# In-degrees from a 261st column of the first edge loop, and counts added on VectorE in a similarity stage

### What is the reference?

```python
# layer 0: attention over edges, softmax by destination
m     = segment_max(score, dst);  ex = exp(score - m[dst])
agg   = segment_sum(ex / segment_sum(ex, dst)[dst] * msg, dst)
# layer 1: normalised convolution
h     = x @ W
deg   = segment_sum(ones, dst)
r     = where(deg > 0, rsqrt(maximum(deg, 1)), 0)
out   = segment_sum(h[src] * (r[src] * r[dst])[:, None], dst)
# layer 2: similarity layer (row = src, col = dst)
h     = x @ W.T + b
alpha = tanh(sum(h[row] * h[col], axis=1))
out   = segment_sum(h[col] * alpha[:, None], row)
deg   = clip(segment_sum(ones, row), 1, None)
out   = 0.1 * h + 0.9 * out / deg[:, None]
```

### What does the change do?

The weighted rows of layer 0's edge loop get one more element, set to 1.0 once, and the product takes 261 columns; VectorE adds the last one to a degree tile that stays in SBUF. The reading of the table in `l1g_deg` goes. In the similarity stage VectorE adds the 25 count tiles of a column tile (a sum over the innermost axis of a rearranged view), and one product with ones takes the place of 25.

```diff
@@ gcn, stage l1g_deg
-            @block.sync
-            def _(sp):
-                load_table(sp, rows, cnt, loaded, freed)
...
-                def degree(it, k, slot):
-                    dve.wait_ge(loaded[slot], k * 16 + 16)
-                    nc.vector.tensor_reduce(deg[:, ds(it, 1)], cnt[:, slot], AX_X, ALU.add).then_inc(freed, 1)
...
-                nc.vector.tensor_scalar(root[:], deg[:], 1.0, None, ALU.max).then_inc(deg_ready, 1)
+                nc.vector.tensor_scalar(root[:], R.deg[:], 1.0, None, ALU.max).then_inc(deg_ready, 1)
+                ch.link(nc.vector.tensor_scalar(some[:], R.deg[:], 0.0, None, ALU.is_gt))
                 dve.wait_ge(root_ready, 1)
                 ch.link(nc.vector.reciprocal(root[:], root[:]))
-                ch.link(nc.vector.tensor_scalar(deg[:], deg[:], 0.0, None, ALU.is_gt))
-                ch.link(nc.vector.tensor_tensor(R.dis[:], root[:], deg[:], ALU.mult))
+                ch.link(nc.vector.tensor_tensor(R.dis[:], root[:], some[:], ALU.mult))
@@ similarity_gnn, tensor
-                    for i in range(T):
-                        ins = nc.tensor.matmul(po[:, b, D:D + 1], cnt[:, b, i, :], R.ones[:, 0:1], start=(i == 0),
-                                               stop=(i == T - 1))
-                    ins.then_inc(out_ready, 1)
+                    pe.wait_ge(count_ready, jt + 1)
+                    nc.tensor.matmul(po[:, b, D:D + 1], counted[:, b], R.ones[:, 0:1], start=True, stop=True
+                                     ).then_inc(out_ready, 1)
@@ similarity_gnn, vector, behind the last weights of a tile
+                    nc.vector.tensor_reduce(counted[:, b], cnt[:, b].rearrange("p t n -> p n t"), AX_X, ALU.add
+                                            ).then_inc(count_ready, 1)
@@ hgt_edges
-    TAIL_W = 16
+    ONE = HGT_W
+    CODE = HGT_W + 4
+    TAIL_W = 20
...
-        Z = 2 * HGT_W
+        Z = 2 * CODE
...
-                nc.gpsimd.memset(Gt[:, :, :, HGT_W:HGT_W + TAIL_W], 0.0).then_inc(cleared, 1)
+                nc.gpsimd.memset(Gt[:, :, :, ONE:ONE + 1], 1.0).then_inc(cleared, 1)
+                nc.gpsimd.memset(Gt[:, :, :, CODE:HGT_W + TAIL_W], 0.0).then_inc(cleared, 1)
...
-                        ins = nc.tensor.matmul(po[:, 0:HF1], hot[:, k % RING, a], Gt[:, k, a, D:HGT_W],
+                        ins = nc.tensor.matmul(po[:, 0:HF1 + 1], hot[:, k % RING, a], Gt[:, k, a, D:ONE + 1],
...
                     dve.wait_ge(summed, i + 1 + RING)
+                    n = R.deg[:, ds(t, 1)]
+                    nc.vector.tensor_tensor(n, n, po[:, HF1:HF1 + 1], ALU.add)
                     nc.vector.tensor_tensor(a, a, po[:, 0:HF1].rearrange("p (h f) -> p h f", h=HEADS), ALU.add
```

More of the change, by code:

```diff
@@ L753, in gcn @@
     with Stage(nc, name + "_deg") as st:
-        cnt = st.sb("cnt", [P, 2, NP])
-        deg = st.sb("deg", [P, T])
         root = st.sb("root", [P, T])
-        loaded = [st.sem("rows_loaded0"), st.sem("rows_loaded1")]
-        freed = st.sem("rows_used")
+        some = st.sb("some", [P, T])
         root_ready = st.sem("root_ready")
@@ L1748, in similarity_gnn @@
         mw = st.sb("weights", [P, 2, 512])
+        counted = st.sb("counted", [P, 2, P])
         deg = st.sb("deg", [P, 2, 1])
@@ L1758, in similarity_gnn @@
         th_free = st.sem("tanh_slot_free")
+        count_ready = st.sem("count_ready")
         used = st.sem("weights_used")
@@ L2685, in _ @@
                 nc.vector.memset(S.parts[:], 0.0)
+                nc.vector.memset(R.deg[:], 0.0)
                 dve.wait_ge(copied, 3 * G)
@@ L2928, in _ @@
                 dve.sem_inc(multiplied, 1)
-                dve.wait_ge(cleared, 1)
+                dve.wait_ge(cleared, 2)
                 def add_codes(i, k, n):
@@ L3080, in build @@
         R.dis = sb("dis", [P, T])
+        R.deg = sb("deg", [P, T])
         R.ad = sb("a_dst_all", [P, T + 1, HEADS])
```

### Where does the old version spend its time?

The page is one execution under the profiler, slowest core; times in us unless marked ns, Lnnn a source line. Parts: engine busy times, 40 slices in busy tenths (PEclk is TensorE's granted clock), DMA queues, the critical chain, the costliest instruction groups (busy, mean ns, idle before and its releaser), DMA issues. The chain is left out here.

```text
span 10138.2 us, 152250 instructions
## 1 busy us (share of the span) xinstructions
PE 8189.5 (81%) x40291; PEld 5922.0 (58%) x40292; DVE 5388.3 (53%) x13985; ACT 3877.7 (38%) x12006; POOL 3754.6 (37%) x3838
## 2 busy tenths in 40 slices
PE   4886778756664387779998989899979988995999
PEld 2333444435553166359996668666656655664898
DVE  4426777748777501211114661278857876886111
ACT  0125666611111022111113543366646655663333
POOL 3774444316665063000004530165645646561000
PEclk9996787778887598768885559877777777776999
DMA  1054444341111431002210110133423333332000
GB/s 34 13 199 130 115 114 114 91 184 0 0 0 0 159 121 65 0 12 53 52 49 11 12 8 17 35 91 89 89 73 87 92 63 99 89 90 42 16 0 13
DMA packets 468291, 639.26 MB, mean 63 GB/s; under 512 B 250403, under 2 KB 369574, under 8 KB 455080
## 3 DMA queue, kind: packets, MB, share of 16 engines
q0 software_dynamic: 207360, 355.64, 16.6%
q1 hardware_dynamic: 260776, 281.81, 8.5%
HBM read 519.87 MB, written 117.31 MB: 63 GB/s over the span
## 5 line engine op out<-in xcount | busy, mean ns | idle before, releaser
L1453 POOL DMA_INDIRECT l3g_e_rows<-l3g_rows,l3g_e_records x1536 | 1478.4, 962 | 978.9 <-PE l3g_e_sums L1523 505.0
L1523 PE MATMUL l3g_e_sums<-l3g_e_rows,l3g_e_one_hot 128*128 128x260 f32 x3072 | 1139.6, 535 | 4.3 <-DVE xn_all L1628 4.3
L1590 DVE TENSOR_REDUCE l3g_e_block_max<-l3g_e_masked 128x2 f32<-128x1024 f32 x768 | 903.2, 1217 | 116.1 <-PE l3g_e_masked L1512 115.7
L1523 PEld LDWEIGHTS l3g_e_sums<-l3g_e_rows,l3g_e_one_hot 128*128 128x128 f32 x3072 | 765.4, 260 | 206.6 <-issue 24.4
L449 POOL DMA_INDIRECT edge_counts<-l0f_experts_total,l0f_experts_idx x416 | 642.3, 1544 | 402.5 <-issue 245.3
L1561 ACT ACTIVATE l3g_e_rows<-l3g_e_rows 128x64 f32<-128x64 f32 x3072 | 775.4, 335 | 12.5
L2779 POOL DMA_INDIRECT l0g_edges_rows<-hgt_rows,l0g_edges_records x512 | 487.5, 952 | 684.3 <-PE l0g_edges_sums L2831 555.1
L1471 PEld LDWEIGHTS l3g_e_spread<-l3g_dst_max,l3g_e_one_hot_turned 128*128 128x128 f32 x3072 | 436.8, 219 | 273.9 <-issue 273.9
L1471 PE MATMUL l3g_e_spread<-l3g_dst_max,l3g_e_one_hot_turned 128*128 x3072 | 471.5, 280 | 83.9 <-DVEq L1613 41.8
L2890 ACT ACTIVATE l0g_edges_rows<-l0g_edges_rows 128x64 f32<-128x64 f32 x2048 | 514.4, 334 | 4.2
L920 POOL DMA_INDIRECT edge_records<-se_records,se_positions x416 | 404.5, 972 | 168.3 <-issue 127.0
(11 more groups left out here) (742 smaller groups left out, 17796.8 us busy)
## 6 DMA issues: line engine op xcount, KB each, us to landing
hgt_rows<-l0g_r_rows SPq DMA_DIRECT2D x25, 2064.0 KB
edge_counts<-l0g_ap_zeros SPq DMA_DIRECT2D x25, 1600.0 KB
l1g_deg_cnt<-edge_counts SPq DMA_DIRECT2D x25, 1600.0 KB
l1g_cnt<-edge_counts SPq DMA_DIRECT2D x25, 1600.0 KB
l2g_cnt<-edge_counts SPq DMA_DIRECT2D x25, 1600.0 KB
l3g_e_rows<-l3g_rows,l3g_e_records POOLq DMA_INDIRECT x1536
l3g_rows<-xn_all SPq DMA_DIRECT2D x15, 650.0 KB
l3g_e_records<-edge_records SPq DMA_DIRECT2D x384, 24.0 KB
```

The lines of the kernel that those rows point to most:

```text
L1453: nc.gpsimd.indirect_dma_start(out=Gt[:, k, a, 0:ROW_W], out_offset=None, in_=S.table[:, :], in_offset=bass.IndirectOffsetOnAxis(ap=recs[: ...
L1523: ins = nc.tensor.matmul(po[:, 0:HF1], hot[:, k % ROWS4, a], Gt[:, k, a, 0:HF1], start=(a == 0), stop=(a == CHUNKS - 1))
L1590: nc.vector.tensor_reduce(tm[:, k % 2, 2 * half:2 * half + 2], pu[:, 2 * half:2 * half + 2, :], AX_X, ALU.max).then_inc(max_read, 1)
```

### How long did it take before?

| what | value |
|---|---|
| time, median of 3 runs | 10143.75 us (10131.41 to 10169.66) |
| the profiled execution's own time | 10140.23 us |
| span of the profile | 10138.2 us |
| TensorE matmul busy | 8189.5 us (81%) |
| VectorE busy | 5388.3 us (53%) |
| ScalarE busy | 3877.7 us (38%) |
| GpSimd busy | 3754.6 us (37%) |
| mean granted TensorE clock | 0.786 |

### Did it help?

| | before | after |
|---|---|---|
| time, median of 7 runs | 10145.92 us (10131.41 to 10169.66) | 10103.90 us (10089.96 to 10123.13) |
| span of the profile | 10138.2 us | 10100.1 us |
| mean granted TensorE clock | 0.786 | 0.777 |
| packets of instructions on queue 14 | 90 | 261 |

A forecast was written before the change was run, and what follows sets the result against it. The degree stage's reading was taken to lie on the path, TensorE to limit the similarity stage, VectorE to be near the edge loop's limit. 10144 - 147 - 90 + 12 = 9919 us; predicted 9922 us, range 9885 to 10018.

The forecast's parts named there:

- -147 us for the degree stage: Degree stage: VectorE's loads and sums of 25 rows lie on the path and all go, 147 us off.
- -90 us for the similarity stage: Similarity stage: VectorE's sum replaces most count products on TensorE, 3.6 us a tile, 90 us over 25.
- +12 us for layer 0's edge loop: Layer 0's edge loop: one more VectorE addition in each of 128 blocks, taken as 12 us more.
- the first load: Degree stage: the load ahead of the first sum, about 5 us more beside 142.4 us of sums.
- the prediction's own working: Similarity stage: sum ends at 4617.6, one product follows, next tile starts near 4618.4 instead of 4622.2.
- a slower strided sum: Similarity stage: at twice the time the gain nearly goes, kernel about 10010 us; about three chances in ten.
- 20 us as the most: Layer 0's edge loop: 128 small VectorE additions at 0.16 us each cost at most 20 us.
- VectorE's short waits: Layer 0's edge loop: VectorE waited for sums in 46 of 128 blocks, 41.4 us, so near the loop's limit.
- The prediction's worst case: Strided sum four times as long adds 175 us, edge loop loses 64 us: about 10236 us; slower 0.02.

The follow-up runs named there:

- the same sum over neighbours: The changed kernel with the similarity stage's sum reading its 3,200 elements in the order they lie, same size and count, other sums: 10002.06 us, one run.

### Why was the prediction wrong?

**The main cause: loops that were not in the sum.** The forecast added up three stages (-147 us for the degree stage, -90 us for the similarity stage, +12 us for layer 0's edge loop); for every other loop its sum has no term, so their change was put at nothing without a reason. It wasn't nothing: VectorE's program grew, its later loops came to lie elsewhere, and three edge loops began to read their own instructions again in every trip, with VectorE standing still for up to 4 us. In the trace after the change the packets of instructions rose from 90 to 261, the first edge loop took 58 us more, and two loops whose code is untouched took 13.5 and 71.6 us more. With 45 useless fills put ahead of these loops the changed kernel took 9997.1 us instead of 10103.9 and read 91 packets; with 42 of them the kernel before took 10245.5 us instead of 10145.1 and read 262. So about 107 of the 180 us of missing gain are the place of the code, shown in both directions. That the chip grants a lower clock for the added work, or that a new tile moves the others, would have left both runs where they were. The lower clock in these loops (0.72 against 0.78 in the first) goes along with the waits, and it can't be the whole cause: in the loop of layer 2's router the clock was 0.50 before and after, and 13.5 us were lost all the same.

**The degree stage: right.** 147 us were taken off for the reading of the table that goes; the traces show 150 us. There TensorE had nothing to do, and the loads and sums of 25 rows were the stage. The 3 us are the first load: the prediction put the wait for it at about 5 us, and VectorE had stood idle for 8.1 us.

**The similarity stage: the mechanism was right, the size half.** 90 us were forecast from a sum at 3.49 us, and 44.6 us came. The step that failed is the rate of the sum: read with a stride of 512 bytes it takes 5.53 us. With that rate the prediction's own working (sum, one product, next tile) gives 1.8 us a tile, 44 us over 25, which is what came; its own figures for 3.49 us give 3.8 us a tile, 95 us, where it wrote 3.6 and 90. The prediction named a slower strided sum as a chance of three in ten, with all of the gain lost at twice the time; at 1.59 times half of it was left. With the same sum over neighbours it was 3.49 us again and the stage 78 us shorter. On this the Trainium skill's page "SBUF — State Buffer" (section "Door 1: The DMA port swizzle") says that each step to another line of 16 bytes pays a penalty; the trace agrees in direction, 5.53 against 3.49 us. A second part had no term in the sum: TensorE's clock behind the tile's end. While VectorE sums, TensorE stands idle for 4.21 us, and over the next 32 products the granted clock is 0.54, near the lower of the levels 1.2 and 2.4 GHz; they take 6.60 us. Behind a gap of 2.16 us they had 0.68 and took 5.46 us. Against before this part is small, since these products were slow there too, behind 50 products of one column and no gap: 5.92 us on the mean, and 6.20 after the change, 7 us over the stage.

**The first edge loop: an underestimate.** 12 us were taken for the new addition, with 20 us as the most, its own time in 128 blocks. Without the addition, and with no instructions read again, the loop took 1192 us (1189 in before); with it 1219 and 1232 us. The addition itself takes 155 ns, 20 us over 128 blocks, so in this loop it cost more than its own time. The step that failed is the bound: VectorE's short waits (it waited for the sums in only a third of the blocks) were read as slack, and nothing was put down for what a later VectorE does to TensorE. TensorE was busy for 948 us of the loop without the addition and for 975 and 997 us with it, with the same number of instructions, at a granted clock of 0.78 against 0.76 and 0.74. That the delay in VectorE is what lowers the clock is argued from this, not shown by a run of its own. The two causes don't add up in this loop: instructions read again cost it 47 us in the kernel before, the addition alone 28 to 40 us, both together 58 us. The prediction's worst case had 64 us for this loop; that 58 came so near to it is luck, since the reading of instructions was no part of it.

**What stays open.** The counting of edges beside layer 0's experts took 10.4 us more; it did so in every kernel with the change, whatever the number of fills on VectorE, and not in the kernel before with fills. GpSimd's waits that no other engine ended are longer there by 8 us. Its cause was not tried. Open is also which places in VectorE's program make a loop read its instructions again.

Put together: -150 and -45 us of gain, +10 us in the counting and +107 us for instructions read again are -78 us; with 22 us (by the medians) to 43 us (by the loop in the trace with 45 fills) for the addition that gives -56 to -35 us, and 42 us were measured.

### What carries over to other kernels?

In a kernel of long unrolled loops, a change moves all code behind it on the same engine: compare loops that it doesn't touch, look at the packets on the instruction queue and at waits that end in "issue", and try a few dozen idle instructions ahead of the loops before a small result is put down to the change itself. Price a sum over a rearranged view from a row with the same stride, not from one of the same size. Where one engine waits while another takes over its work, look at the waiting engine's clock behind the gap too: here the next 32 products took 6.60 us behind 4.21 us of waiting and 5.46 us behind 2.16 us.

### What did the runs show of the hardware?

- Whether a loop reads its instructions again in every trip changes with the place of its code alone. In the changed kernel the first edge loop did so with no fills and with 10, and not with 45; the router's loop and the first of layer 3 did so with no fills, and not with 10 or 45. In the kernel before no loop did so, and with 42 fills all three did.
- Such a trip cost VectorE one wait of 2.8 to 4.0 us and, in most trips, one of 1.22 us, and the first edge loop of the kernel before 47 us in 16 trips, 2.9 us each.
- A sum of 3,200 f32 elements in each of 128 partitions takes 3.49 us in order and 5.53 us with a stride of 512 bytes; that it is 128 sums of 25 and not one of 3,200 costs nothing.
